# Two layer norms in a row, made as one: one statistic, one root and one normalisation of the tokens

**Profile.** The page is one execution under the profiler, slowest core; times in us unless marked ns, Lnnn a source line. Parts: engine busy times, 40 slices in busy tenths (PEclk is TensorE's granted clock), DMA queues, the critical chain, the costliest instruction groups (busy, mean ns, idle before and its releaser), DMA issues.

```text
span 534.0 us, 8049 instructions
## 1 busy us (share of the span) xinstructions
PE 494.9 (93%) x2588; PEld 284.3 (53%) x2588; DVE 415.5 (78%) x748; ACT 234.5 (44%) x366; POOL 64.1 (12%) x74
## 2 busy tenths in 40 slices
PE   0366799999999999999999999999999999999997
PEld 0345355554545454545545455545455545888875
DVE  5976988788878887888788788778787754768876
ACT  1555644445445545444554544454545431343000
POOL 3633611011001100110020011001100000000000
PEclk9998999999999999999999999999999999999999
DMA  8900000000010001000100100010000500000011
GB/s 218 223 23 1 1 1 1 29 22 22 2 50 0 20 0 50 0 20 8 41 20 0 49 0 20 0 50 0 20 0 21 175 4 20 22 1 0 1 40 40
DMA packets 30115, 16.26 MB, mean 30 GB/s; under 512 B 14696, under 2 KB 28016, under 8 KB 30096
## 3 DMA queue, kind: packets, MB, share of 16 engines
q1 hardware_dynamic: 29920, 15.88, 10.3%
q0 software_dynamic: 176, 0.14, 0.4%
HBM read 14.83 MB, written 1.11 MB: 30 GB/s over the span
## 4 chain that ended last, share of the span: by engine, by line
PE 88%; DVE 7%; ACT 2%; DMA 1%; issue 1%; SPq 0%; DVEq 0%; ACTq 0%
PE psum L917 22%; PE psum L929 22%; PE psum L881 17%; PE psum L1072 8%; PE psum L964 5%; PE psum L890 4%; PE psum L904 4%; PE psum L940 3%; DMA attn_T<-in_ctx_dram 1%; DVE bn L556 1%; DVE probs L566 1%; DVE probs L658 1%; PE psum L1097 1%; PE psum L974 1%; PE psum L953 1%
## 5 line engine op out<-in xcount | busy, mean ns | idle before, releaser
L437 ACT ACTIVATE probs<-psum 128x1024 f32<-128x1024 f32 x128 | 124.2, 1022 | 49.2 <-PE psum L917 49.1
L917 PE MATMUL psum<-q_sb,kT_sb 64*128 64x512 f32 x512 | 127.2, 615 | 2.7 <-ACT probs L437 2.7
L667 DVE TENSOR_TENSOR psum_acc<-psum_acc,probs 128x1024 f32<-128x1024 f32 x96 | 118.3, 1233 | 10.7 <-DVE probs L658 1.6
L929 PE MATMUL psum<-probs,v_sb 128*64 128x512 f32 x512 | 124.2, 605 | 0.0
L658 DVE TENSOR_SCALAR probs<-probs 128x1024 f32<-128x1024 f32 x128 | 89.9, 703 | 37.2 <-ACT probs L437 37.1
L881 PE MATMUL psum<-wkv_h,ctxT_h 128*128 128x256 f32 x256 | 76.7, 299 | 1.9 <-DVE rope_b L627 1.9
L929 PEld LDWEIGHTS psum<-probs,v_sb 128*64 128x64 f32 x512 | 31.0, 136 | 84.9 <-issue 83.8
L881 PE MATMUL psum<-wkv_l,ctxT_h 128*128 128x256 f32 x256 | 72.8, 284 | 0.0
L881 PE MATMUL psum<-wkv_h,ctxT_l 128*128 128x256 f32 x256 | 72.7, 284 | 0.0
L917 PEld LDWEIGHTS psum<-q_sb,kT_sb 64*128 64x128 f32 x512 | 44.0, 186 | 42.6 <-issue 33.9
L410 ACT COPY kT_sb<-psum 128x256 f32<-128x256 f32 x64 | 23.9, 374 | 79.5 <-PE psum L890 79.5
(11 more groups left out here) (117 smaller groups left out, 526.8 us busy)
## 6 DMA issues: line engine op xcount, KB each, us to landing
rden_b<-rden_scratch SPq DMA_DIRECT2D x32, 128.0 KB, 2.8
attn_T<-in_ctx_dram SPq DMA_DIRECT2D x4, 512.0 KB, 9.8
w_raw<-in_L_xattn_Wkv_dram SPq DMA_DIRECT2D x16, 128.0 KB, 2.2
W_nat<-in_L_ffn_W_dram SPq DMA_DIRECT2D x1, 2048.0 KB, 8.5
x_sb<-in_x_dram SPq DMA_DIRECT2D x2, 512.0 KB, 7.5
w_raw<-in_L_xattn_Wq_dram SPq DMA_DIRECT2D x8, 128.0 KB, 2.2
wo_sb<-in_L_xattn_Wo_dram SPq DMA_DIRECT2D x1, 1024.0 KB
cosT<-in_L_xattn_cos_dram SPq DMA_DIRECT2D x4, 128.0 KB, 4.1
```

Of the source, the lines that this page charges most:

```text
L437: nc.scalar.activation(probs[:, j % P_SLOTS, :, :], scores[j % 2], ACT.Exp, scale=SCALE).then_inc(exp_done, 1)
L667: nc.vector.tensor_tensor(psum_acc[:, b_, :], prev, chunk, ALU.add).then_inc(summed, 1)
L917: last = nc.tensor.matmul(scores[j % 2][:, h, :], kT_sb[head_rows(h), b_, j * PART:(j + 1) * PART], q_sb[head_rows(h), b_, :], start=True, ...
L929: last = nc.tensor.matmul(o_ps[64 * h:64 * h + 64, :], v_sb[:, b_, j, h * DHEAD:(h + 1) * DHEAD], probs[:, j % P_SLOTS, h, :], start=(j == ...
```

**Starting point.**

| | before |
|---|---|
| time, median of 3 runs | 535.94 us (534.57 to 535.95) |
| the profiled execution: its time / its span | 535.83 us / 534.0 us |
| TensorE matmul busy (PE) | 494.9 us, 93% of the span |
| VectorE busy (DVE) | 415.5 us, 78% |
| ScalarE busy (ACT) | 234.5 us, 44% |
| GpSimd busy (POOL) | 64.1 us, 12% |
| chain that ended last, by engine | PE 88%, DVE 7%, ACT 2%, DMA 1%, issue 1% |

**Computes.**

```python
def _layernorm(x, axis=-1, eps=1e-05):
    m = jnp.mean(x, axis=axis, keepdims=True)
    v = jnp.var(x, axis=axis, keepdims=True)
    return (x - m) / jnp.sqrt(v + eps)

def layer_norm(x, g, b):                       # EPS = 1e-05
    mu = jnp.mean(x, axis=-1, keepdims=True)
    var = jnp.mean(jnp.square(x - mu), axis=-1, keepdims=True)
    return (x - mu) * jax.lax.rsqrt(var + EPS) * g + b
...
lat = layer_norm(latents, ln_lat_g, ln_lat_b)
ctx = layer_norm(context, ln_ctx_g, ln_ctx_b)
q = (lat @ Wq).reshape(b, n, HEADS, DHEAD).transpose(0, 2, 1, 3)
kv = ctx @ Wkv
...
x = x + _L0_xattn_ref(_layernorm(x, axis=-1), ctx_1024, ...)
x = x + _L0_ffn_ref(_layernorm(x, axis=-1), L0_ffn_wg, L0_ffn_W, L0_ffn_b)
```

**Change tried.** The second norm of rows that were just normalised sees a mean of 0 and a variance of var / (var + eps). So both together multiply (x - mean) by 1 / sqrt(var (1 + eps) + eps squared). The variance column of the token tiles is now made that way, the context's as before, and the tokens are normalised once. The second statistics, root and normalisation are dropped in both halves, and the counts of the later roots move from 5 to 3.

```diff
@@ -461,11 +461,10 @@
 
             inverse_roots(1, slice(0, GR))
             normalise_ctx(0)
-            inverse_roots(2, slice(0, NTB))
             act.wait_ge(consts_loaded, 80)
             for g in range(TURNS):
                 scale_turned(0, g)
-            inverse_roots(3, slice(0, GR))
+            inverse_roots(2, slice(0, GR))
             normalise_ctx(1)
             copy_q(0, 0)
             copy_v(0, 0, 0)
@@ -473,7 +472,6 @@
             scale_turned(1, 0)
             copy_v(0, 0, 2)
             scale_turned(1, 1)
-            inverse_roots(4, slice(0, NTB))
             copy_kt(0, 0, 0)
             scale_turned(1, 2)
             copy_v(0, 0, 3)
@@ -495,7 +493,7 @@
             copy_den(last_unit, 1)
 
             def roots_x1(g):
-                inverse_roots(5 + g, slice(g * NTB, (g + 1) * NTB))
+                inverse_roots(3 + g, slice(g * NTB, (g + 1) * NTB))
 
             def copy_x1T(g):
 
@@ -562,6 +560,10 @@
             def add_eps(sl):
                 nc.vector.tensor_scalar(var[:, sl], mv[:, sl, 1], EPS, None, ALU.add).then_inc(var_ready, 1)
 
+            def add_eps_twice(sl):
+
+                nc.vector.tensor_scalar(var[:, sl], mv[:, sl, 1], 1.0 + EPS, EPS * EPS, ALU.mult, ALU.add)
+
             def normalise(dst, src, t, at):
                 return nc.vector.tensor_scalar(dst[:, t, :], src[:, t, :], mv[:, at + t, 0:1], rstd[:, at + t:at + t + 1],
                                                ALU.subtract, ALU.mult)
@@ -575,34 +577,22 @@
                     dve.wait_ge(ctx_loaded[2 * half + n], 16)
                     t0 = half * ST + n * ST // 2
                     stats(ctx_n[:, t0:t0 + ST // 2, :], NTB + n * ST // 2)
-                add_eps(slice(0, GR))
+                add_eps_twice(slice(0, NTB))
+                add_eps(slice(NTB, GR))
 
             def normalise_rows(half):
 
                 x0, c0 = half * NTB, half * ST
                 if half:
                     dve.wait_ge(act_normed, ST // 2)
-                inverse_std(slice(0, GR), 2 * half + 1)
+                inverse_std(slice(0, GR), half + 1)
                 nc.vector.scalar_tensor_tensor(out=shift[:, :], in0=mv[:, NTB:NTB + ST // 2, 0], scalar=-1.0,
                                                in1=rstd[:, NTB:NTB + ST // 2], op0=ALU.mult, op1=ALU.mult).then_inc(shift_made, 1)
                 for t in range(NTB):
                     last = normalise(x_n, x_sb, x0 + t, -x0)
-                then(last)
+                last.then_inc(x_normed, 2)
                 for t in range(ST // 2, ST):
                     normalise(ctx_n, ctx_n, c0 + t, NTB - c0).then_inc(ctx_normed, 1)
-
-            def stats_again(half):
-                x0 = half * NTB
-                stats(x_n[:, x0:x0 + NTB, :], 0)
-                add_eps(slice(0, NTB))
-
-            def normalise_x_again(half):
-
-                x0 = half * NTB
-                inverse_std(slice(0, NTB), 2 * half + 2)
-                for t in range(NTB):
-                    last = normalise(x_n, x_n, x0 + t, -x0)
-                last.then_inc(x_normed, 2)
 
             def split_turned(half, g):
 
@@ -686,8 +676,6 @@
             x_stats(0)
             ctx_stats(0)
             normalise_rows(0)
-            stats_again(0)
-            normalise_x_again(0)
             x_stats(1)
             ctx_stats(1)
             normalise_rows(1)
@@ -695,9 +683,7 @@
             dve.wait_ge(sin_negated, 1)
             rope(0, 0)
             rope(0, 1)
-            stats_again(1)
             rope(0, 2)
-            normalise_x_again(1)
             rope(0, 3)
             for g in range(CTX_TURNS, TURNS):
                 split_turned(1, g)
@@ -729,7 +715,7 @@
 
             def x1_normalise(g):
                 ts, tiles = slices(g)
-                inverse_std(ts, 5 + g)
+                inverse_std(ts, 3 + g)
                 for t in tiles:
                     normalise(x_1n, x_1, t, 0).then_inc(x1n_made, 1)
```

**Predicted.** The prediction took TensorE to bound the main loop, with the change acting in the opening ahead of it. It summed 1.6 + 0.2 = 1.8 us, so 535.94 - 1.8 = 534.1 us, 8 times in 10 between 532.4 and 535.4.

**Effect.** About level: a run takes 0.48% less time than it did.

| | before | after |
|---|---|---|
| median | 536.2 us (534.57 to 536.87, 6 runs) | 533.38 us (532.86 to 534.04, 6 runs) |
| ratio after / before | | 0.9952, 95% interval 0.9937 to 0.9968 |
| the profiled execution: its time / its span | 535.83 us / 534.0 us | 534.04 us / 532.2 us |

The ratio is 2.6 us of 536.2 (1.7 to 3.4 us by its interval).

The account below looks back on a forecast made before the run.

Parts of the forecast that it names:

- GpSimd, not VectorE, is the limit afterwards: Opening, first half: with tokens ready early, GpSimd's two token groups follow straight behind its four context groups and set the limit.
- The 1.6 us for the first half: Opening: GpSimd's last token low part, which releases the first query projection, ends at 29.29 instead of 30.88 us, gaining 1.6 us.
- The second half's statistics and roots come earlier, and wait for nothing worse: Opening, second half's rows: their statistics and roots also move earlier and meet no worse wait; no size was given.
- The second half's 0.2 us root: Second half's second norm: only its 0.20 us root on ScalarE is in the chain of waits, so 0.2 us is gained.
- The clock, named as the way to the other side: TensorE idles longer before its new start; slow clock over four more twelve-matmul blocks costs some 2.2 us, ending at 536.3 us.
- the predicted sum of 1.8 us: Whole kernel: 1.6 us from the first half plus 0.2 us from the second half's root, passed on to the end.

**Why the prediction was right, and one term too small.**

**The main cause.** The gain comes from the first half's second norm, which VectorE ran while GpSimd was splitting the first weights and the turned context. By itself that norm is 4.7 us: that was measured with both norms in place and GpSimd held back until they were done. Beside GpSimd it was 10.1 us: four normalisations of 128x256 took 5.25 us instead of 1.38 us, while GpSimd made its own splits, of which four low parts took 5.13 us. The tokens came at 25.57 us, when GpSimd had nearly run out of context; it then idled 1.58 us, and TensorE's first projection waited for it until 30.93 us. With the change it starts at 28.65 us. Dropping the second norm in the first half alone gave a ratio of 0.9955, all of the 0.9952 of the whole change; in the second half alone 0.9991, with 1 inside the interval. The eight traces, of the kernels before and after and of the experiments, agree: the start of the first projection moves from 27.08 to 31.46 us, and the execution's time less that start is 504.4 to 505.4 us in all of them.

The Trainium skill, page "SBUF — State Buffer", section "Who interferes with whom", states: "only the shared port pair causes contention, and it's an exclusive lock", the pair being the one that VectorE and GpSimd share. The trace agrees for VectorE: 1.31 us for each normalisation beside 1.28 us for each GpSimd operation, against 0.35 us alone, is one wait for each. It does not show GpSimd wait as long: its operations grew by 0.05 us only, from 1.23 to 1.28 us.

**GpSimd, not VectorE, is the limit afterwards: right.** After the change its low parts run without a gap from 21.22 us, and TensorE's start is released by the last of them. When the loads of the weights, with which GpSimd begins, were moved ahead, TensorE's start moved from 28.65 to 27.08 us. The median moved from 533.38 to 532.48 us, which is not clear of noise: the ratios to before, 0.9952 and 0.9942, have overlapping intervals.

**The 1.6 us for the first half: too small; this is the step that was mis-sized.** The prediction let GpSimd's two token parts follow straight behind its four context parts, with the start and durations of the trace before; that put their end at 29.29 us instead of 30.88 us. They ended at 28.59 us: 0.34 us because the weights landed earlier in that execution (17.50 instead of 17.84 us), which is chance, and 0.36 us because the six low parts, back to back and beside less of VectorE's work, took 7.37 us instead of 5.13 + 2.60 = 7.73 us. So that term measured 2.3 us in this pair of traces, and 1.95 us without the chance of the landing. The prediction took the 5.25 us of the dropped normalisations as their own length and did not ask why four operations needed 3.8 times as long as the same four elsewhere; that the neighbour on GpSimd was stretching them, and they its parts a little, is the step that it lacked.

**"The second half's statistics and roots come earlier, and wait for nothing worse": earlier they came, but into a new wait, and how much this needed is open.** The root now waits behind ScalarE's scaling of the tokens (4.20 us of idle time on VectorE); even so ScalarE began the second half's context rows at 29.44 us instead of 33.14 us. With the tokens released early but the dropped norm's operations left on VectorE as spare work, the median of twelve runs was 536.02 us, a ratio of 1.0010: at the median, early tokens without the shorter work gave nothing. The one traced execution of it, 534.22 us, started the first projection at 29.79 us and held no late rows. In the trace before, ScalarE's copy of the queries, held behind the second half's context rows, ended at 35.68 us, where the first keys and values were done at 35.66 us: two paths ended together, and the chain of waits runs along ScalarE's. That the second path is what held the longer executions with the spare work is argued from this, not seen. In a second trace of the kernel before the first path alone was the longer one: ScalarE waited 0.62 us for TensorE's first values, and the time was 535.89 us, as in the first trace (535.83 us).

**The second half's 0.2 us root: it left the chain of waits, and gave about half of that.** The copy of the keys behind it took 0.38 us of the chain instead of 0.27 us, so 0.09 us were gained, too little to be timed; the kernel without the second half's second norm was 0.6 us under before, with an interval that holds no change.

**The clock, named as the way to the other side: it came, for a part of the gain.** After the change half of the clock was granted from 47.6 to 50.0 us, where it had been 0.87, and 0.67 us were given back there; 0.35 us more went right behind the first projection, and 0.40 us were won in a block of twelve matmuls between the two. Of the 2.3 us at the first projection, 1.8 us were left at 51 us and at the end of the profiled execution. That this is the predicted sum of 1.8 us is luck: the first half gave 0.7 us more than its term, the clock took 0.6 us and the root gave 0.1 us less. Over all runs the gain was 2.6 us; its interval, 1.7 to 3.4 us, holds the predicted 1.8 us, and the time of 533.38 us lay inside the range.

**What to carry to other kernels.**

When a group of operations takes several times as long as the same shape elsewhere in the trace, look at what runs beside it before its time is called its own: here 4.7 us of work had become 10.1 us through the neighbour on GpSimd. Removing work from an engine pays only up to the next engine that the stage waits for: of 10.9 us saved on VectorE, the kernel kept 2.6 us. Where two paths end within a few hundredths of a microsecond, as in the first trace here, an edit may have to shorten both, and one trace of a stage that starts with a load shows only one of several ways in which they meet.

**What the runs showed of the hardware.**

- Beside each other VectorE lost and GpSimd hardly did. Small VectorE operations of a few elements for each partition, 0.16 to 0.17 us alone, took up to 1.19 us beside GpSimd, normalisations 1.31 us instead of 0.35 us; GpSimd's low parts took 1.28 us instead of 1.23 us. The statistics were not touched: four took 1.40 us with GpSimd busy or silent.
- The landing of the same loads moves from execution to execution: with the order of loads unchanged and nothing holding it back, GpSimd started on the weights between 16.88 and 18.51 us in six traces. In the one trace of the kernel before with the earliest landing, this did not help it (projection at 31.19 us with 16.88 us, 30.93 us with 17.84 us).
- The granted clock of before reads 1.00 from 27.7 to 34.5 us, yet the first projection's 512-column matmuls stand 0.43 us apart there, as they do after the change, where 0.54 is granted from 28.5 to 33.5 us. Here the spacing of like matmuls told the level, and the granted clock did not.
